# A graph layer's head on one core: ranks begin behind tile 12 of X's product, the second half's statistics precede the map of columns, the columns' buckets are read behind twelve groups

## The edit

VectorE takes the second half's statistics before it derives the map of columns, where they stood behind the map and the two comparisons for the buckets; `x_scales(1)` comes before the comparisons and the first rank. TensorE starts the early ranks behind tile 12 of the product, one behind each tile, where it started them behind tile 5, two behind three tiles. The pieces of the map are spread behind later tiles, the buckets counted behind tile 24 in bank 5, and VectorE reads them behind the one-hot blocks of the twelve groups, ahead of the first table, where it read them from bank 6 ahead of the first group.

```diff
-        EL_AFTER, LB_AFTER, ED_AFTER, BID_AFTER = (8, 8, 10), (9, 9, 11), (11, 13, 18), 20
-        RANKS_PER_TILE = (2, 3)
+        EL_AFTER, LB_AFTER, ED_AFTER, BID_AFTER = (16, 16, 18), (17, 17, 19), (19, 20, 23), 24
+        RANKS_FROM = 12
...
             V.tensor_copy(flat(TP), flat(S0I)).then_inc(tp_ready, 1)
+            x_statistics(1)
...
             V.tensor_copy(DD[:, :, 0:1], DC[:, SA:SETS, 0:1]).then_inc(dd_ready, 1)
-            for part in range(2):
-                V.tensor_scalar(CMP[:, part, :], iota_c[:, :], CBP[:, part:part + 1], None, ALU.is_ge).then_inc(bid_cmp, 1)
...
             def column_buckets():
-                dve.wait_ge(bid_sum, 1)
...
-                chain.link(V.tensor_scalar(BID[0:1, 0:rounds, 0:RC], bank[6][0:1, 0:whole].rearrange("p (r c) -> p r c", c=RC),
+                chain.link(V.tensor_scalar(BID[0:1, 0:rounds, 0:RC], bank[5][0:1, 0:whole].rearrange("p (r c) -> p r c", c=RC),
...
-            x_statistics(1)
-            slot_rank(0)
             x_scales(1)
-            for g in range(1, EARLY_RANKS):
+            for part in range(2):
+                V.tensor_scalar(CMP[:, part, :], iota_c[:, :], CBP[:, part:part + 1], None, ALU.is_ge).then_inc(bid_cmp, 1)
+            for g in range(EARLY_RANKS):
                 slot_rank(g)
             group_columns()
-            column_buckets()
...
             slots_of(0, GA + 4)
+            dve.wait_ge(bid_sum, 1)
...
+            column_buckets()
             table(1, 0, COLS_A)
...
             def bucket_of_columns():
                 pe.wait_ge(bid_cmp, 2)
-                pe.wait_ge(ed_read, 2)
-                T.matmul(bank[6][0:1, 0:COLS], ...)
+                pe.wait_ge(rank_read[1], EARLY_RANKS)
+                T.matmul(bank[5][0:1, 0:COLS], ...)
...
+                while ranked < min(EARLY_RANKS, t + 1 - RANKS_FROM):
+                    rank(ranked)
+                    ranked += 1
                 if t == BID_AFTER:
                     bucket_of_columns()
-                while ranked < min(EARLY_RANKS, RANKS_PER_TILE[0] * (t - 3) // RANKS_PER_TILE[1]):
-                    rank(ranked)
-                    ranked += 1
-            pe.wait_ge(bid_ready, 1)
-
+            pe.wait_ge(ed_read, len(PIECES))
...
             close_table(0, COLS_A)
+            pe.wait_ge(bid_ready, 1)
             late_rank(0)
```

More of the change, by code:

```diff
@@ L1137, in column_buckets @@
             def column_buckets():
-                dve.wait_ge(bid_sum, 1)
                 rounds = BIDS - 1
                 whole = rounds * RC
-                chain.link(V.tensor_scalar(BID[0:1, 0:rounds, 0:RC], bank[6][0:1, 0:whole].rearrange("p (r c) -> p r c", c=RC),
+                chain.link(V.tensor_scalar(BID[0:1, 0:rounds, 0:RC], bank[5][0:1, 0:whole].rearrange("p (r c) -> p r c", c=RC),
                                            -1.0, float(C), ALU.add, ALU.mult))
-                V.tensor_scalar(BID[0:1, rounds, 0:COLS - whole], bank[6][0:1, whole:COLS],
+                V.tensor_scalar(BID[0:1, rounds, 0:COLS - whole], bank[5][0:1, whole:COLS],
                                 -1.0, float(C), ALU.add, ALU.mult).then_inc(bid_ready, 1)
@@ L1727, in bucket_of_columns @@
                 pe.wait_ge(bid_cmp, 2)
-                pe.wait_ge(ed_read, 2)
-                T.matmul(bank[6][0:1, 0:COLS], ones[0:TILES, 0:1], CMP[0:TILES, 0, :], start=True, stop=False)
-                T.matmul(bank[6][0:1, 0:COLS], BW[0:TILES, 0:1], CMP[0:TILES, 1, :], start=False, stop=True).then_inc(bid_sum, 1)
+                pe.wait_ge(rank_read[1], EARLY_RANKS)
+                T.matmul(bank[5][0:1, 0:COLS], ones[0:TILES, 0:1], CMP[0:TILES, 0, :], start=True, stop=False)
+                T.matmul(bank[5][0:1, 0:COLS], BW[0:TILES, 0:1], CMP[0:TILES, 1, :], start=False, stop=True).then_inc(bid_sum, 1)
             for _ in range(2):
```

## The computation

```python
xn = _layernorm(x, axis=-1)
msgs = edge_val[:, None] * X[edge_col]
h = jax.ops.segment_sum(msgs, edge_row, num_segments=N_NODES)
return h @ W.T + b
...
x = x + _L0_gnn_ref(xn, src, dst, edge_weight, ...) + _L0_mix_ref(xn[None], ...)[0]
x = x + _L0_ffn_ref(_layernorm(x, axis=-1)[None], ...)[0]
```

## Baseline

| | |
|---|---|
| time, median of 3 runs | 919.85 us (919.35 to 922.76) |
| the profiled execution | 919.64 us, its span 917.9 us |
| PE busy | 762.2 us (83%) |
| DVE busy | 687.4 us (75%) |
| POOL busy | 579.7 us (63%) |
| ACT busy | 417.0 us (45%) |
| granted clock from 20 to 40 us | 0.82 of full speed |
| granted clock from 40 to 60 us | 0.93 |
| granted clock from 60 to 80 us | 1.00 |

### Its profile

How to read it: one execution, slowest core, us unless ns; L and a number is a source line. 1 busy time by engine, 2 the same in 40 slices (tenths; PEclk the granted TensorE clock), 3 DMA queues, 4 the chain that set the end, 5 groups by cost and what they waited for, 6 DMA issues and landing times.

```text
span 917.9 us, 14011 instructions
## 1 busy us (share of the span) xinstructions
PE 762.2 (83%) x4337; PEld 622.6 (68%) x4337; DVE 687.4 (75%) x1952; ACT 417.0 (45%) x1010; POOL 579.7 (63%) x648
## 2 busy tenths in 40 slices
PE   7598958887878758888888788788887687999997
PEld 5467947666667635666666667666665436999997
DVE  8979876999898635654666598898888577666686
ACT  2466673848548213333333342333423136666551
POOL 3946677888877467777777577777777200533452
PEclk9799978999999979999999799999999789999999
DMA  8110023333333133433434243443434601000000
GB/s 252 46 70 31 1 82 91 93 86 93 87 89 92 50 104 103 127 104 104 126 104 127 79 127 107 129 126 106 127 107 119 55 0 59 13 24 25 24 31 32
DMA packets 38993, 76.87 MB, mean 84 GB/s; under 512 B 9811, under 2 KB 22536, under 8 KB 38920
## 3 DMA queue, kind: packets, MB, share of 16 engines
q0 software_dynamic: 21120, 57.70, 23.2%
q1 hardware_dynamic: 17800, 18.29, 6.2%
HBM read 69.48 MB, written 6.48 MB: 83 GB/s over the span
## 4 chain that ended last, share of the span: by engine, by line
PE 38%; DVE 20%; issue 7%; ACT 3%; DVEq 1%; POOLq 0%; POOL 0%; ACTq 0%
PE bank L2009 14%; DVE X L1287 8%; PE bank L1804 8%; PE bank L1852 5%; DVE ARENA L1275 3%; PE bank L1859 2%; PE bank L1640 2%; PE bank L1867 2%; PE bank L1978 1%; PE bank L1762 1%; PE bank L1915 1%; DVE TX L1380 1%; DVE KS L1335 1%; DVE TX L1385 1%; DVE ST L1386 1%
## 5 line engine op out<-in xcount | busy, mean ns | idle before, releaser
L697 POOL DMA_INDIRECT ARENA<-xg_rows,ARENA x440 | 421.5, 958 | 154.5 <-issue 127.3
L1287 DVE TENSOR_TENSOR X<-bank,X 128x256 f32 x440 | 184.6, 420 | 150.2 <-PE bank L1804 127.0
L1804 PE MATMUL bank<-ARENA 128*128 128x256 f32 x880 | 228.9, 399 | 60.2 <-DVE X L1287 40.8
L1804 PEld LDWEIGHTS bank<-ARENA 128*128 128x128 f32 x880 | 165.1, 197 | 103.9 <-DVE X L1287 41.7
L1275 DVE TENSOR_SCALAR ARENA<-iota,ARENA 128x128 f32<-128x128 f32 x440 | 163.9, 378 | 0.1
L1762 PE MATMUL bank<-OIA,ASA 128*128 128x128 f32 x676 | 91.5, 300 | 14.1 <-issue 6.4
L1762 PEld LDWEIGHTS bank<-OIA,ASA 128*128 128x128 f32 x676 | 89.6, 215 | 18.1 <-issue 15.8
L814 ACT ACTIVATE OIA<-iota,LANE 128x128 f32<-128x128 f32 x286 | 85.9, 388 | 5.9 <-PE bank L1762 5.6
L984 ACT ACTIVATE HF<-bank,FB 128x262 f32<-128x262 f32 (+1 forms) x96 | 47.1, 490 | 42.6 <-DVE HFL L1578 24.1
L724 POOL TENSOR_TENSOR XN<-XN,B2C 128x256 f32<-128x256 f32 x25 | 18.8, 751 | 61.5 <-DVE B2C L1570 61.5
L2009 PE MATMUL bank<-QH,W1L 128*128 128x262 f32 (+1 forms) x192 | 56.0, 292 | 1.7 <-DVE W1L L1539 1.7
(11 more groups left out here) (313 smaller groups left out, 1536.2 us busy)
## 6 DMA issues: line engine op xcount, KB each, us to landing
ARENA<-xg_rows,ARENA POOLq DMA_INDIRECT x440
FW1A<-in_exp_w SPq DMA_DIRECT2D x8, 512.0 KB, 3.9
xg_rows<-XGS SPq DMA_DIRECT2D x12, 256.0 KB, 2.1
out<-YO SPq DMA_DIRECT2D x24, 128.0 KB, 1.7
X<-in_x SPq DMA_DIRECT2D x1, 1664.0 KB, 12.3
X<-in_x SPq DMA_DIRECT2D x1, 1536.0 KB, 7.9
FW<-in_exp_w SPq DMA_DIRECT2D x2, 512.0 KB, 4.4
QKVW<-in_qkv_wT SPq DMA_DIRECT2D x1, 768.0 KB
```

The lines of the kernel that those rows point to most:

```text
L697: pool.indirect_dma_start(RING[:, at, :], None, xg_dram, bass.IndirectOffsetOnAxis(ap=SIX[:, c:c + 1], axis=0)).then_inc(gathered[at // HA ...
L1287: V.tensor_tensor(xt, pair_bank(pair)[:, half * C:(half + 1) * C], xt, ALU.add).then_inc(x_added, 1)
L1804: ins = T.matmul(pair_bank(pair)[:, u * C:(u + 1) * C], SEL[:, t % 2 * HAND + k, :], RING[:, h * HAND + k, :], start=True, stop=True)
```

## Expected

The prediction took VectorE's way to the first one-hot block as the bound: 1.0 us from the map's last piece plus 1.4 from the buckets, 2.4, with a little for the clock 2.7 us; forecast 917.2 us, range 914.3 to 920.6.

## On the chip

Run time stayed within half a per cent, down by 0.42%.

| | before | changed |
|---|---|---|
| median of 8 runs each | 920.5 us (919.35 to 922.76) | 917.15 us (914.3 to 917.93) |
| the profiled execution, its span | 919.64 us, 917.9 us | 917.26 us, 915.5 us |
| ratio of the runs | | 0.9958 (95% interval 0.9943 to 0.9973) |

The kernel became faster by 0.4%, between 0.3% and 0.6%. In the page after, PE is busy for 761.1 us, DVE for 687.8 us: the work is the same, it stands elsewhere.

What follows compares the result with a forecast made beforehand.

Steps and rivals of the forecast that it cites:

- The 9.23 us stall at the second rank: TensorE's wait for VectorE's late reading of the first rank; six tiles or so of the first half run in it.
- Map and statistics are done near 37 us: VectorE before the ranks: statistics from near 24.5 us for 7.5 us, then the map until about 37 us.
- The last piece of the map: Behind tile 23, ending last ahead of the first one-hot block: near 63.0 us against 64.0, 1.0 us gained.
- The buckets leave the path: VectorE ahead of the first one-hot block: 0.55 us waiting and 0.8 reading go, 1.4 us; free in 3.12 us idle.
- The earlier start is carried to the end at full size: From the first one-hot block through groups, table and gathers to the end: the whole 2.4 us lead stays.
- The strongest way to the other side: TensorE held back at tiles 16 to 23, last piece 5 us later, about 924.8 us; slower by over 0.5%: chance 0.07.
- the two parts it was built on: Ahead of the first one-hot block: last piece of the map sooner, 1.0 us, and buckets off the path, 1.4 us.
- the allowance for a better clock: Without TensorE's long stall the granted clock is perhaps better: a little on top of 2.4 us, making 2.7 us.

Runs made afterwards that it cites:

- second execution: The changed kernel once more, unaltered, beside the kernel before on the same chip: median 916.71 us of 10 runs, ratio 0.9957 (0.9941 to 0.9973).

## Afterwards

### Why the prediction was right, and where a step of it was not

The main cause of the measured outcome is that VectorE starts the first one-hot block (the comparisons that turn ranks and the map of columns into operands for TensorE, whose products give the first table) 3.04 us sooner. That is counted from a cast ahead of everything that the change touches, 43.66 us instead of 46.70; a second execution had 43.78. By the clock of each execution it is 68.45 us instead of 71.03, 2.58 us, because this execution came to the cast 0.46 us later. Counted from the cast, the last piece of the map is taken 1.17 us sooner, and the way from there to the block is 1.87 us shorter: 1.30 us by the two reads of the buckets and the wait ahead of them, 0.57 us by two small copies. With only the buckets' reads moved the block started 1.33 us sooner, with all but that move 2.14. From the cast, the first table followed 1.99 us sooner in one execution and 2.85 us sooner in another, and the whole took 917.15 us instead of 920.5 (ratio 0.9958, interval 0.9943 to 0.9973).

- **The 9.23 us stall at the second rank is put to use by some six tiles of X's product that need nothing from VectorE.** Right that the stall goes to good use, wrong in what the tiles need. The stall shrank to 3.51 us. But TensorE stood again, at tile 8, because ScalarE takes the second half's deviations behind tile 7 in its own program and there waited 3.52 us for VectorE's statistics. It had them at 33.17 us instead of 39.43, so VectorE's new order has a part of its own in the gain. It isn't enough alone: with TensorE's ranks and pieces put back and all else kept, the stall was back at 9.27 us and the last piece was taken at 64.14 us, as before. The new places with VectorE's old order were not run; that they would gain nothing, as ScalarE would wait until 39.4 us, is argued and not shown.
- **Map and statistics are done near 37 us, the first rank is read near 41, the last ends near 59 or 60.** 34.97, 41.71 and 59.15 us. The map was mis-sized: 5.3 us before, 1.9 us behind the statistics. It didn't matter, as VectorE then waited 2.88 us for the first rank.
- **The last piece of the map, which TensorE spreads in six pieces, lands near 63.0 us, 1.0 us gained.** Right. It landed at 63.30 us and was taken 1.17 us sooner, counted from the cast (0.71 without that; 1.05 in the second execution). That it is what ends last was shown by putting it behind tile 21 instead of 23: counted from the cast, the first block started another 1.91 us sooner.
- **The buckets leave the path, 1.4 us, and cost nothing at the table.** Right: 1.33 us with this part alone, and the two reads (0.74 us) fell into the wait for the table.
- **Left out: 0.57 us.** Two small copies behind the map took 0.94 us before and 0.37 after. Before, GpSimd was still adding the bias to a tile of X when they ran; now it was through at 60.3 us.
- **The earlier start is carried to the end at full size, with perhaps a little more from a better granted clock without the long stall.** This is the step that failed. Up to 60 us the clock was indeed better, 0.91 instead of 0.82 from 20 to 40 us and 1.00 instead of 0.93 from 40 to 60, but from 60 to 80 us it was worse, 0.74 instead of 1.00. Work that ends early on TensorE leaves idle time in front of what it waits for next: 5.83 us ahead of the first group instead of 2.32. The granted clock fell to its lower level of 1.2 GHz, and 52 products of the first groups took 8.86 us; in another execution of the same program 7.47. With TensorE fed products of zeros in that idle time, each 26 took 3.17 us, and from the first block to the table it was 44.57 us instead of 45.55. The other execution of the changed kernel had 44.57 us too. So behind the first block the clock took between nothing and 1.0 us away. The Trainium skill, page "TensorE: Matmul & The Clock Gate", section "Why this matters for your kernels", warns of idle gaps between bursts of matmuls, behind which the engine is back at its lower clock; the rows agree, 5.83 us of idle time and then 0.50. Its section "What's actually happening" says that how many products run cold varies from run to run; the two executions agree, 8.86 us and 7.47 us for the same 52.
- **The strongest way to the other side**, that one rank behind every tile and a later map hold TensorE back until the last piece lands 5 us late, didn't come about. Between the ranks VectorE waited only 0.28 and 0.34 us, and TensorE was busy for 19.93 of the 20 us from 40 to 60 us.

The forecast of 2.7 us lay near the measured 3.35 us because the two parts it was built on are there (1.17 and 1.30 us). That it lay as near as it did is in part luck: the 0.57 us left out and the 0 to 1.0 us lost to the clock work against each other, and the allowance for a better clock has no measured gain behind it. What stays open is whether the whole gained more than the table did. The two comparisons gave 3.35 and 3.96 us between the medians, with lower ends of the intervals near 2.5 us, and the table leads of the two traces, counted from the cast, are 1.99 and 2.85 us. A lead of 2.85 us fits without anything more, one of 1.99 us does not; a part gained behind the table is neither shown nor excluded.

### What to carry to other kernels

When an engine that runs in order waits for a slow one, put work that doesn't need the slow one in front of the wait, and then look for what ends last behind it: here the place of one small product (the last piece of the map, two tiles sooner) was worth 1.9 us at the next stage, nearly as much as all the reordering (2.1 us), though the whole time did not resolve it. Reads that nobody needs yet belong into a later wait of the same engine; here that cost nothing at the later place, as long as their producer isn't placed so late that the reader waits for it (2.53 us in one run here). For TensorE, count idle time that moves, and not only idle time that goes: what it gains early, it may spend waiting and then run at the lower clock. And count two traces from a common instruction ahead of the change: here the executions differed by up to 0.7 us before they reached it.

### What the runs showed of the hardware

Many small operations of VectorE took two to six times as long here while GpSimd was at work. The copy of 128x5 elements that ends the map took 0.70 us before, at 29.14 us, with GpSimd busy on the rank tables (5.32 of 5.50 us from 24.5 to 30.0); in the changed kernel it took 0.16 us, with GpSimd idle from 32.9 to 35.05 us. The whole map took 5.3 us and 1.9 us. Other engines were busy before too, but two steps of the statistics in the changed kernel show GpSimd's part by itself. First GpSimd's rows, then VectorE's:

```profile
30.67 1.06 POOL L658 TENSOR_TENSOR EPC<-LCOL,LANE 128x416 f32<-128x416 f32 x1
31.81 1.09 POOL L659 TENSOR_TENSOR EPC<-EPC,ARENA 128x416 f32<-128x416 f32 x1
```

```profile
30.68 1.10 DVE L1016 TENSOR_TENSOR NM<-ST 128x13 f32<-128x13 f32 x1
...
31.89 1.04 DVE L1019 SCALAR_TENSOR_TENSOR RS<-RS 128x13 f32<-128x13 f32 x1
```

Each slow one ends within 0.05 us of the end of GpSimd's instruction (31.78 and 31.73, 32.93 and 32.90). From 31.89 to 32.90 us TensorE, ScalarE and the DMA engines did nothing. In the kernel before the same two took 0.17 and 0.16 us, where each stood at the change from one of GpSimd's instructions to the next. About half of what the map gained was lost again beside GpSimd: the statistics took 8.1 us instead of 7.5, their scales 1.3 instead of 0.7, the comparisons for the buckets 2.6 instead of 2.1.

In every trace the two copies ahead of the slots took 0.94 or 0.95 us where GpSimd was still adding to X (the kernel before, the one with only the buckets moved, and the one with TensorE's old places), and 0.37 us where it was through. The Trainium skill, page "SBUF — State Buffer", section "SBUF: two separate sides", says that the two engines share a pair of ports under an exclusive lock: where VectorE's operation runs in a two-port mode or reads two inputs from SBUF, the later one waits for the other's whole instruction. The rows agree: the two slow steps last until GpSimd's instruction ends, and beside GpSimd's instructions of about 0.7 us (5.82 us for eight), seven of the map's eleven operations took 0.64 to 0.81 us, against 0.16 to 0.37; the other four took 0.18 to 0.23 us either way. No run here takes GpSimd's work away and leaves all else, so the lock as the cause is the page's statement and not shown by a run.
